# A fused attention and feed-forward kernel: the context's scale comes first, and GpSimd adds up more of the factors

## What was changed

- The last unit of ctx is loaded and reduced in two halves.
- The x4 rounding on VectorE, which stood before the ctx scale, now comes behind it. The offset of the first ctx tile (c0) is computed by ScalarE straight from the unscaled tile with a scale of its own (SWU), while VectorE writes the scaled tile to a free buffer ("lift").
- Of the second half's units, GpSimd makes the sums "fours" of all, "twos" of 8, 9, 10, 11, 14 and 15, and the last addition, now called "ones", of all eight. VectorE keeps "twos" of 12 and 13.
- GpSimd gets waits: "way.1" for VectorE's second flow, "way.9" for the end of x7's rounding; way.2 to way.4 stand at the end of its order.
- On TensorE the rank sums of units 0 to 3 are cut in halves (suma, sumb) and put between other products; the second products of the second half run in another order.
- All loops of the engines are written as order strings, with some operations exchanged with their neighbours.

```diff
+Q_DIRECT = [('c', 0)]
+Q_ACT = [q for q in QSEQ if q not in Q_DIRECT]
...
 VECTOR_ORDER = """
-    round.c0 less.c0 round.c1 less.c1 round.c2 less.c2 round.c3 less.c3 round.c4 less.c4 round.c5
-    less.c5 round.c6 less.c6 round.c7 less.c7 ranks.4 add.0 add.1 add.2 inverse.0 ranks.5 inverse.1
-    ranks.6 low.0 inverse.2 ranks.7 low.1 add.3 ftop.0 add.4 inverse.3 low.2 inverse.4 fscale.0 add.5
-    flow.00 flow.01 round.x7 low.3 less.x7 inverse.5 add.6 result.00 twos.8 result.01 low.4 inverse.6
-    add.7 twos.9 low.5 twos.10 inverse.7 result.02 twos.11 twos.12 low.6 twos.13 twos.14 result.03
-    twos.15 low.7 ftop.1 result.04 fscale.1 result.05 flow.10 flow.11 result.06 flow.12 result.07
-    result.10 result.11 result.12 result.13 result.14 result.15 result.16 result.17
+    keep.0 peak.0 peak.1 keep.1 peak.2 peak.3 peak.4 peak.5 ctx.0 root.0 peak.6 peak.7 peak.8 take.0 peak.9
+    peak.10 take.1 ctx.1 take.2 peak.11 peak.12 take.3 peak.13 ctx.2 peak.14 take.4 peak.15 peak.16 peak.17
+    peak.18 peak.19 peak.20 take.5 ctx.3 peak.21 take.6 peak.22 ctx.4 take.7 peak.23 peak.24 ctx.5 peak.25
+    peak.26 peak.27 peak.28 peak.29 ctx.6 peak.30 peak.31 xtop.0 xmax.0 xscale.0 ctx.7 ctx.8 ctx.9 ctx.10 ctx.11
+    ctx.12 ctx.13 ctx.14 ctx.15 ctx.16 ctop.0 cscale.0 lift.c0 alpha.0 round.x4 round.c0 less.x4 less.c0
+    round.c1 round.c2 less.c1 round.c3 less.c2 less.c3 round.c4 round.c5 less.c4 less.c5 round.c6 round.c7
+    less.c6 less.c7 ranks.4 add.0 add.1 add.2 inverse.0 ranks.5 inverse.1 add.3 low.0 ranks.6 inverse.2 low.1
+    ranks.7 inverse.3 low.2 ftop.0 add.4 fscale.0 add.5 flow.00 flow.01 round.x7 inverse.4 inverse.5 low.3
+    result.00 add.6 less.x7 twos.13 result.01 low.4 inverse.6 add.7 low.5 inverse.7 result.02 low.6 result.03
+    twos.12 low.7 ftop.1 result.04 fscale.1 result.05 flow.10 result.07 flow.11 flow.12 result.06 result.15
+    result.13 result.11 result.10 result.16 result.14 result.17 result.12
 """
 POOL_ORDER = """
-    round.x5 less.x5 fours.8 fours.9 round.x6 less.x6 fours.10 fours.11 fours.12 fours.13 fours.14
-    bias.0 bias.1 bias.2 fours.15 bias.3 bias.4 bias.5 bias.6 bias.7
+    xn.0 mask.0 xn.1 xn.2 xn.3 mask.1 mask.2 mask.3 xn.4 mask.4 xn.5 xn.6 xn.7 mask.5 mask.6 mask.7 floor.x0
+    round.x0 less.x0 round.x1 less.x1 round.x2 round.x3 less.x2 less.x3 round.x5 round.x6 less.x5 fours.8 bias.0
+    twos.8 fours.9 bias.1 twos.9 less.x6 fours.10 fours.11 fours.12 way.1 fours.13 fours.14 way.9 twos.10
+    twos.11 ones.10 ones.9 ones.11 ones.8 ones.13 bias.2 bias.3 fours.15 twos.14 ones.14 twos.15 ones.12 ones.15
+    bias.4 bias.5 bias.6 bias.7 way.2 way.3 way.4
 """
 TENSOR_ORDER = """
-    ranks.0 ranks.1 chunk.0 chunk.1 third.0 chunk.2 third.1 chunk.3 third.2 chunk.4 third.3 chunk.5
-    third.4 chunk.6 third.5 chunk.7 third.6 third.7 ranks.2 product.3 turn.0 ranks.3 turn.1 product.4
-    turn.2 product.5 fmax.0 product.6 turn.3 second.00 turn.4 second.01 product.7 turn.5 second.02
-    second.03 turn.6 second.04 turn.7 second.05 fmax.1 second.06 second.07 second.10 second.11 second.12
-    second.13 second.14 second.15 second.16 second.17
+    maskrow.0 biasrow.0 xnt.0 xnt.1 xnt.2 xnt.3 xnt.4 xnt.5 xnt.6 xnt.7 xspread.0 cspread.0 suma.0 sumb.0 suma.1
+    sumb.1 third.0 chunk.0 suma.2 chunk.1 third.1 chunk.2 third.2 chunk.3 third.3 sumb.2 third.4 chunk.4 third.5
+    chunk.5 chunk.6 third.6 chunk.7 third.7 suma.3 product.3 turn.0 sumb.3 turn.1 product.4 turn.2 product.5
+    fmax.0 product.6 turn.3 second.00 second.01 turn.4 product.7 turn.5 second.02 turn.6 second.03 turn.7
+    second.04 second.05 fmax.1 second.07 second.06 second.15 second.13 second.11 second.10 second.16 second.14
+    second.17 second.12
 """
...
+        def summed(f):
+            if f in SUMS_PE:
+                return f_summed, SUMS_PE.index(f) + 1
+            return (f_done, SUMS_DVE.index(f) + 1) if f in SUMS_DVE else (f_whole, SUMS_POOL.index(f) + 1)
...
+                    if (w, u) == ('c', C_UNITS - 1):
+                        sp.dma_start(ring_slot(i)[:, 0:D], src[:, 0:D]).then_inc(st_in[ring_of(i)], 16)
+                        sp.dma_start(ring_slot(i)[:, D:2 * D], src[:, D:2 * D]).then_inc(c_last, 16)
+                    else:
+                        sp.dma_start(ring_slot(i), src).then_inc(st_in[ring_of(i)], 16)
...
+            def add_fours(f):
+                po.wait_ge(*f_arrival(f))
+                s = f_slot(f)[0]
+                po.tensor_tensor(s[:, 0:D], s[:, 0:D], s[:, D:2 * D], ALU.add).then_inc(f_pooled, 1)
+            def add_twos(f):
+                po.wait_ge(f_pooled, FOURS.index(f) + 1)
+                s = f_slot(f)[0]
+                po.tensor_tensor(s[:, 0:2 * BW], s[:, 0:2 * BW], s[:, 2 * BW:4 * BW], ALU.add).then_inc(f_twos_pool, 1)
+            def add_ones(f):
+                po.wait_ge(*twos_done(f))
+                s = f_slot(f)[0]
+                po.tensor_tensor(s[:, 0:BW], s[:, 0:BW], s[:, BW:2 * BW], ALU.add).then_inc(f_whole, 1)
...
+            def give_way(what):
+                if what < sum(NP):
+                    po.wait_ge(flo_done, what + 1)
+                else:
+                    po.wait_ge(*q_done(QSEQ.index(Q_DVE[-1])))
...
+                if QSEQ[m] in Q_DIRECT:
+                    act.wait_ge(sw_ready, 1)
+                    act.activation(d, c_tile(QSEQ[m][1])[0], ACT.Abs, scale=col(SWU)).then_inc(d_done, 1)
+                else:
+                    act.wait_ge(y_scaled, Q_ACT.index(QSEQ[m]) + 1)
+                    act.activation(d, y, ACT.Abs, scale=ULP_AT).then_inc(d_done, 1)
...
             def ctx_max(u):
-                src, arrival = c_unit(u)
-                dve.wait_ge(*arrival)
+                src, arrival = c_unit(min(u, C_UNITS - 1))
+                if u >= C_UNITS - 1:
+                    src = src[:, (u - C_UNITS + 1) * D:(u - C_UNITS + 2) * D]
+                dve.wait_ge(*(arrival if u < C_UNITS else (c_last, 16)))
                 dve.tensor_reduce(cmx[:, u:u + 1], src, AX_X, ALU.max, apply_absolute_value=True) \
...
+            def ctx_top(_):
+                dve.wait_ge(cabs_done, C_UNITS + 1)
+                dve.tensor_reduce(col(CTOP), cmx[:, :], AX_X, ALU.max).then_inc(ctop_ready, 1)
+            def ctx_scale(_):
                 dve.wait_ge(cmax_ready, 1)
                 step(dve.tensor_reduce(col(CG), ps_t[:, 0:P], AX_X, ALU.max))
                 step(dve.tensor_scalar(col(AC), col(CG), EPS_Q, None, ALU.max))
                 step(dve.reciprocal(col(TMP2), col(AC)))
+                dve.tensor_scalar(col(SWU), col(TMP2), FP8_MAX * ULP_AT, None, ALU.mult).then_inc(sw_ready, 1)
                 dve.tensor_scalar(col(SW), col(TMP2), FP8_MAX, None, ALU.mult).then_inc(sw_ready, 1)
+                dve.wait_ge(sw_ready, 2)
+            def lift(m):
+                y, _, _ = quantised(m)
+                dve.wait_ge(xnt_done, TB)
+                dve.tensor_scalar(y, c_tile(QSEQ[m][1])[0], col(SW), None, ALU.mult).then_inc(d_direct, 1)
+            def product_scale(_):
+                step(dve.tensor_scalar(col(ACD), col(AC), 1.0 / FP8_MAX, None, ALU.mult))
+                step(dve.scalar_tensor_tensor(col(ALPHA), col(W), 0.5 / FP8_MAX, col(ACD), ALU.mult, ALU.mult))
...
-                dve.wait_ge(f_pooled, f - KT + 1)
+                dve.wait_ge(f_pooled, FOURS.index(f) + 1)
                 s = f_slot(f)[0]
-                dve.tensor_tensor(s[:, 0:2 * BW], s[:, 0:2 * BW], s[:, 2 * BW:4 * BW], ALU.add).then_inc(f_half, 1)
-                dve.wait_ge(f_half, f - KT + 1)
+                dve.tensor_tensor(s[:, 0:2 * BW], s[:, 0:2 * BW], s[:, 2 * BW:4 * BW], ALU.add).then_inc(f_twos_dve, 1)
+            def add_ones(f):
+                dve.wait_ge(*twos_done(f))
+                s = f_slot(f)[0]
                 dve.tensor_tensor(s[:, 0:BW], s[:, 0:BW], s[:, BW:2 * BW], ALU.add).then_inc(f_done, 1)
```

More of the change, by code:

```diff
@@ L110, with at @@
 FFN_SEQ = [tuple(int(d) for d in w.split('.')[1]) for w in TENSOR_ORDER.split() if w.startswith('second')]
+def at(order, kinds):
+    return [w for w in order.split() if w.split('.')[0] in kinds]
+SUMS_PE = [int(w.split('.')[1]) for w in at(TENSOR_ORDER, ('sumb',))]
+SUMS_DVE = [int(w.split('.')[1]) for w in at(VECTOR_ORDER, ('ranks', 'ones'))]
+SUMS_POOL = [int(w.split('.')[1]) for w in at(POOL_ORDER, ('ones',))]
+FOURS = [int(w.split('.')[1]) for w in at(POOL_ORDER, ('fours',))]
+TWOS_DVE = [int(w.split('.')[1]) for w in at(VECTOR_ORDER, ('twos',))]
+TWOS_POOL = [int(w.split('.')[1]) for w in at(POOL_ORDER, ('twos',))]
 def run_order(order, steps):
@@ L354, in _, with normalise @@
                              pattern=[[-1, P]], channel_multiplier=1).then_inc(const_ready, 1)
[L357 to L363, removed]
+            def normalise(t):
+                if t == 0:
+                    po.wait_ge(ra_own, 1)
                 if t >= 2:
@@ L367, in _, with add_mask, floor_y @@
                     .then_inc(xn_done, 1)
[L368 to L378, removed]
```

(88 more changed lines are left out.)

118 lines of the change are left out of this document (48 added, 70 removed).

## What the kernel has to compute

```python
def fp8(x):   # 448 is the largest value of the format
    scale = 448.0 / jnp.maximum(jnp.max(jnp.abs(x)), 1e-12)      # over the WHOLE tensor
    return jnp.clip(x * scale, -448.0, 448.0).astype(jnp.float8_e4m3fn).astype(jnp.float32) / scale

# x: (4, 1024, 1024), ctx: (4, 1024, 1024), mask: (4, 1, 1024), factors: (8, 1024, 1024)
x = x + jnp.einsum('bmk,bkn->bmn', fp8(layernorm(x)), fp8(ctx)) + mask
x = x + jnp.einsum('btd,rde->bte', layernorm(x), factors) / sqrt(8) + bias
```

## Baseline

| | before |
|---|---|
| time, median of 3 runs | 227.43 us (226.28 to 231.7) |
| time of the profiled execution | 224.4 us |
| its span on the slowest core | 222.6 us (cores 219.6 to 222.6) |
| PE busy | 119.1 us (54%) |
| DVE busy | 177.0 us (80%) |
| ACT busy | 153.8 us (69%) |
| POOL busy | 89.5 us (40%) |
| DMA | 52.59 MB, 236 GB/s over the span |

### Its profile

One profiled execution on the slowest core, in us unless ns is written; L12 is line 12 of the kernel. 1 busy time (PEld: TensorE's weight loads), 2 busy tenths in 40 slices (PEclk: granted clock), 3 DMA queues, 4 the chain that ended last, 5 costly groups with the idle time before them and its releaser, 6 DMA issues.

```text
span 222.6 us, 2191 instructions; the slowest of 8 cores (219.6 to 222.6 us)
## 1 busy us (share of the span) xinstructions
PE 119.1 (54%) x714; PEld 86.2 (39%) x714; DVE 177.0 (80%) x220; ACT 153.8 (69%) x229; POOL 89.5 (40%) x54
## 2 busy tenths in 40 slices
PE   5400033363330000000599569998869498799995
PEld 2000023252220000000484127754456387788884
DVE  0348798989999799977979999998999999861111
ACT  2499999899999944996099998889956092530000
POOL 1000079967800000999600009994679922000000
PEclk9999999999999999999999999999999799999999
DMA  4999999999999999999999975529960000121111
GB/s 132 236 312 331 347 352 339 339 359 333 344 349 347 340 356 343 347 300 303 347 324 340 342 271 188 190 106 289 284 266 27 25 4 19 50 70 46 53 47 50
DMA packets 9232, 52.59 MB, mean 236 GB/s; under 512 B 1026, under 2 KB 3074, under 8 KB 3076
## 3 DMA queue, kind: packets, MB, share of 16 engines
q1 hardware_dynamic: 9220, 52.44, 70.5%
HBM read 50.34 MB, written 2.10 MB: 236 GB/s over the span
## 4 chain that ended last, share of the span: by engine, by line
DVE 37%; PE 22%; DMA 21%; issue 8%; ACT 7%; SPq 3%; ACTq 1%; DVEq 0%
PE ps_f L821 17%; DMA stage<-x_rest 15%; DVE cmx L536 7%; DMA wq<-c_rest 6%; DVE sqm L541 6%; DVE wq L577 4%; DVE ctxo L572 4%; DVE f_lo L666 3%; DVE xo L641 3%; PE ps_t L719 2%; DVE f_lo L698 2%; PE ps_att L748 2%; ACT f_hi L422 2%; ACT ps_att L433 2%; DVE xnT L560 2%
## 5 line engine op out<-in xcount | busy, mean ns | idle before, releaser
L719 PE MATMUL ps_t<-ident,nbuf 128*128 128x128 f32 x128 | 24.9, 359 | 44.5 <-POOL nbuf L366 22.4
L821 PE MATMUL ps_f<-f_hi,xnT 128*128 128x256 f16 x256 | 43.5, 274 | 4.5 <-DVE f_lo L698 3.0
L719 PEld LDWEIGHTS ps_t<-ident,nbuf 128*128 128x128 f32 x128 | 20.4, 187 | 50.7 <-POOL nbuf L366 28.9
L821 PE MATMUL ps_f<-f_lo,xnT 128*128 128x256 f16 x128 | 35.2, 275 | 0.0
L541 DVE TENSOR_REDUCE sqm<-ps_att 128x1 f32<-128x1024 f32 x22 | 26.3, 1218 | 7.5 <-ACT ps_att L433 7.5
L748 PE MATMUL ps_att<-wq,xqT 128*128 128x512 bf16 x112 | 26.1, 380 | 5.1 <-DVE wq L577 5.1
L821 PEld LDWEIGHTS ps_f<-f_hi,xnT 128*128 128x128 f16 x256 | 25.3, 99 | 8.2 <-issue 5.2
L740 PE MATMUL ps_t<-ident,sc 128*128 128x128 f32 x4 | 1.5, 374 | 43.9 <-DVE sc L628 24.5
L388 POOL TENSOR_TENSOR xnT<-xnT,dscr 128x1024 f32<-128x1024 f32 x6 | 14.2, 2363 | 24.3 <-ACT dscr L446 24.3
L366 POOL TENSOR_SCALAR nbuf<-xo,ra,ta 128x1024 f32<-128x1024 f32 x8 | 9.5, 1194 | 31.0 <-DVE ta L618 27.6
L706 DVE SCALAR_TENSOR_TENSOR xo<-ps_f,sc,xo 128x256 f32<-128x256 f32 x16 | 7.7, 481 | 17.5 <-PE ps_f L821 17.5
(11 more groups left out here) (125 smaller groups left out, 324.9 us busy)
## 6 DMA issues: line engine op xcount, KB each, us to landing
stage<-x_rest SPq DMA_DIRECT2D x9, 1024.0 KB, 21.1
stage<-fac SPq DMA_DIRECT2D x8, 1024.0 KB, 17.5
stage<-c_rest SPq DMA_DIRECT2D x7, 1024.0 KB, 13.6
ctxo<-fac SPq DMA_DIRECT2D x6, 1024.0 KB, 7.9
wq<-c_rest SPq DMA_DIRECT2D x5, 1024.0 KB, 13.6
xo<-x_own SPq DMA_DIRECT2D x4, 1024.0 KB, 12.1
ctxo<-c_own SPq DMA_DIRECT2D x4, 1024.0 KB, 26.5
wq<-x_rest SPq DMA_DIRECT2D x3, 1024.0 KB, 33.3
```

The source lines that it names most:

```text
L719: last = pe.transpose(dst[:, k * P:(k + 1) * P], src[:, k * P:(k + 1) * P], ident[:, :])
L821: last = pe.matmul(dst, nT[:, t, s, k * P:(k + 1) * P], ff[:, cb, k, :], start=(k == 0 and i == 0), stop=(k == KT - 1 and i == len(parts) ...
```

## Timing with the edit

Faster: a run takes 4.7% less time than it did.

| | before | changed |
|---|---|---|
| median of the first runs | 228.94 us (226.28 to 231.7, 4 runs) | 217.99 us (216.03 to 219.95, 4 runs) |
| ratio, undisturbed runs | 1 | 0.9533, 95% interval 0.942 to 0.9646 |
| profiled execution: time, span | 224.4, 222.6 us | 216.5, 214.7 us |
| second series, another chip | 225.22 us | 215.1 us (4 runs), ratio 0.9583 (0.953 to 0.9637) |
| DVE busy | 177.0 us | 163.5 us |

The kernel is faster by 4.7%, with an interval from 3.5 to 5.8%; on the other chip by 4.2%. Some runs of the first series had the cores of one die at a lower TensorE clock; they are in the medians and not in the ratio.

A forecast was written before the change was run, and what follows sets the result against it. VectorE was taken to set the pace twice, in the rounding after the last ctx unit and between the products (busy 37.27 of 39 us). 227.4 less 2 and 4 gave 221.4 us, range 217.5 to 225.5.

The forecast's parts named there:

- both places: VectorE sets the pace in the rounding after the last ctx unit (gain about 2 us) and between the products (4 us).
- a longer serial chain on GpSimd: Between the products, GpSimd, stopped at its waits, finishes the last sums after VectorE would have: 229 us; slower given 0.06.
- such collisions: Between the products, 256-column VectorE additions take 2.45 us under a GpSimd addition, 0.42 undisturbed; removed additions with collisions: 8 to 11 us.
- the second stage: Between the products, VectorE loses six 512-column and eight 256-column additions to GpSimd; counted gain 4 us.
- bound of 7.95 us of idle time: Between the products, TensorE's 7.95 us of idle time limits what moving the additions can gain.
- GpSimd's added work: Additions moved between the products cost GpSimd an estimated 15 us; busy for 19.62 of 39 us, it can fit them.
- The ctx stage: Rounding after the last ctx unit: savings less the x4 operations and lift put into the tile chain, net about 2 us.
- The halved last reduction: End of the ctx loads: halving the last unit's 2.29 us reduction saves about 1.1 us.
- x4 behind the scale and c0's direct offset: Ctx rounding: save about 2.7 and 1 us, against two x4 operations of 1.2 us each and a lift of 0.6.
- The tail: End of the kernel: the last products, on TensorE alone, stay as they are.
- The other side: GpSimd's longer chain ends the last sums late, factor maximum 4 us later, time 229 us; slower given 0.06.

## Afterwards

### Why the prediction was right, and where a step of it was not

The time fell inside the range: 217.99 us where 221.4 was named and 217.5 to 225.5 given, at the lower edge, and faster by 4.7%, as "faster" had been given 0.62. That it lies inside is luck: two of the four runs (216.03 and 216.5 us) lie below the range, and so do all four runs of the changed kernel on a second chip (214.49 to 216.98). The forecast took 6 us off, and 10.1 were measured on one chip (225.22 to 215.1 us). The direction and both places were right; the sizes were not, and one step of the mechanism was missing.

**The main cause.** Most of the gain lies between the first second product and the second half's maximum. There the kernel took 35.8 us to the start of the final 192 products, and takes 30.7. It comes from two parts of the change together: GpSimd takes additions from VectorE, and GpSimd stops to let a VectorE operation with two SBUF inputs through. With both, the kernel took 215.1 us; with the additions moved and the waits left out 223.45 us; with the waits and the additions back on VectorE 219.78 us; with neither 224.27 us; the kernel before on the same chips 225.2 us. Without the waits one such VectorE operation lasted 11.11 us in place of 1.33, and TensorE stood idle for 10.1 us behind it. These four times were all taken with the new orders of TensorE and VectorE. With neither part, those orders make this stretch 2.5 us longer than it was (38.3 us against 35.8), so a piece of the 9.2 us between 224.27 and 215.1 only makes that good.

**The waits: the step that failed.** The prediction spoke of the waits only as a risk, a longer serial chain on GpSimd that would end late, at 229 us, and counted no gain for them. It knew that a VectorE addition takes 2.45 us beside GpSimd and 0.42 alone, and priced such collisions one operation at a time, as work that leaves VectorE. It missed that a longer row of GpSimd additions without a wait makes the collision longer: the VectorE operation waits for the end of the row, not of one addition. Leaving the waits out cost 8.4 us, of which the first split alone took 6.0 (from the first factor reduction on VectorE to the end of the split of the first half's sums in two float16 parts, 32.94 us in place of 26.90, median of the cores). VectorE was held for about 11 us on four of the eight cores. On the other four it got in early, and each time GpSimd's next addition began 0.06 or 0.07 us after its input had landed, so it had been waiting for it. The page "SBUF — State Buffer" of the Trainium skill (section "SBUF: two separate sides") says that a VectorE operation with two SBUF inputs and a GpSimd operation that reads SBUF exclude each other: the one that starts first has the shared port pair for its whole instruction, and the other is fully blocked. This case's traces agree that they exclude each other and that an input in PSUM escapes it (1.28 us beside GpSimd's additions). If only the instruction that started first held VectorE up, it would have gone on after 0.25 us, when that addition ended; here it was held over several more, for 11.11 us in all, and the measurement decides.

**The move of the additions: right in kind, and near in size where the waits stand.** The prediction counted 4 us for the second stage. With the waits kept and the additions back on VectorE the kernel lost 4.7 us. Against the kernel before, the stretch from the first split to the second half's maximum became 5.3 us shorter, reading the maximum back 0.35, and the rest behind it 0.55 longer, which makes 5.1 us. TensorE's idle time between the first of the second products and the final 192 fell from 5.15 to 2.16 us, and its busy time by 1.4 us with the stretch at a granted clock of 0.52 that had followed one of the idle times; the prediction's bound of 7.95 us of idle time held a wait for the factor split as well, and nothing for the clock. GpSimd's added work was put at 15 us; the moved additions took 14.1 us on the slowest core (7.9 for the six of 512 columns, 6.2 for the eight of 256). GpSimd's busy time grew by less, 11.8 us (101.3 less 89.5), so its other work ran shorter. The page "Perfetto Trace Analysis" of the Trainium skill (section "Optimizing Scalar/DVE Operations") warns that moving work between VectorE and GpSimd might not help because of the port that they share. That is so here without the waits (0.8 us), and not with them (4.7 us).

**The first split: a term that was left out.** It took 28.75 us before and takes 26.90. The two parts above do not explain this, as with neither of them it took 27.05 us. VectorE's new order has one block of small operations of a layernorm less ahead of the split (before, it stood at 155.72 to 156.67 us with 0.21 us of idle time ahead of it); that would be about 1.2 of the 1.7 us, by an estimate from these numbers. No run undid it alone.

**The ctx stage: about 2 us, measured 1.6, with the terms mis-sized.** The halved last reduction was to save 1.1 us. It saved nothing: with the last unit loaded whole the kernel took 214.85 us, since the halves arrived about 1.3 us later. For x4 behind the scale and c0's direct offset the prediction's terms left 0.7 us (2.7 and 1, less two operations of 1.2 and one of 0.6, which took 0.75); they brought 1.1 us when they alone were undone (215.98 against 214.85 us). Another 0.8 us of the 1.6 for the rounding of the ctx tiles came from a term that the prediction did not have, most likely the interleaved order of the tiles (both roundings, then both second steps of two neighbouring tiles), 2.27 us a tile and not 2.41; no run undid that order alone.

**The tail.** "The last products, on TensorE alone, stay" held: 27.15 us before, 27.70 after.

**The other side.** GpSimd's chain did become the last one before the maximum: its last addition ended at 183.03, ScalarE took the maxima of the sums, and VectorE, idle for 3.32 us, went on at 184.31. But the maximum was read 8.4 us earlier than before (184.89 against 193.32 us) and not 4 us later.

### What to carry to other kernels

Before work is moved from VectorE to GpSimd, look for VectorE operations with two SBUF inputs on the critical path beside it: what GpSimd's row costs them is the length of the row up to its next wait, not of one instruction. A wait on GpSimd just there can be worth more than the move itself (in this kernel 8.4 us, where the move without it brought 0.8), and an operation that reads one input from PSUM needs none (1.28 us here). In this kernel, halving the last load to shorten the reduction behind it did not pay, because the halves landed 1.3 us later.

### What the runs showed of the hardware

- A VectorE operation with two SBUF inputs took 11.11 us beside a row of GpSimd additions (nine of them from its start on, without a gap) and ended 1.08 us after the row did; with the sums on VectorE and no waits it took 8.26 us on one core beside such a row, and ended 1.08 us after that.
- It got in early only where GpSimd's next addition had to wait for its input, even for less than 0.1 us: on three cores after 2.6 us (3.64 to 3.68 us in all), on one at once (1.33 us). The input had landed 0.06 or 0.07 us before that addition began; on the four cores with 11 us it had landed at least 0.36 us before. The GpSimd addition behind it then took up to 3.33 us in place of 2.34.
- The same operation on an input in PSUM took 1.28 us beside the same additions.
- A 1 MB unit loaded as two halves was complete about 1.3 us later than as one load (105.8 against 104.4 us).
- After 2.81 us without a matmul, in the kernel before, TensorE's granted clock was 0.52 for the next 3 us, and eight transpositions took 1.94 us in place of 1.04.
